# Key and value projections in 32-column matmuls, and one context load moved in the SyncE queue of a perceiver block

## The chip, the core and the metric

The kernel runs on one core of a Trainium2 chip. The metric is device time in microseconds (us) of one execution. TensorE is called PE here, VectorE DVE, ScalarE ACT, GpSimd POOL and SyncE SP; PEld is the row of the profile in which PE's weight loads stand.

## The reference, cut to what matters

Three blocks follow one another: a cross attention of 64 queries over a context of 1601 rows for each of 32 batches, a gated linear attention with a feed forward network, and a slot network. The change touches only the first:

```python
q = (query @ Wq + bq).reshape(B, Nq, H, D).transpose(0, 2, 1, 3)        # B=32, Nq=64, H=16, D=8
k = (key_value @ Wk + bk).reshape(B, Nkv, H, D).transpose(0, 2, 1, 3)   # Nkv=1601, 96 -> 128 channels
v = (key_value @ Wv + bv).reshape(B, Nkv, H, D).transpose(0, 2, 1, 3)
attn = softmax(clip(einsum('bhqd,bhkd->bhqk', q, k) * scale))
x = einsum('bhqk,bhkd->bqhd', attn, v).reshape(B, Nq, Cq) @ Wo + bo
```

## The kernel before, in words

**The loop.** Batches are worked in pairs, an even one (u = 0) and an odd one (u = 1). One pair is one pass j of a hardware loop; the first and the last of the 16 passes are written out, the 14 between them are the loop (`pe_body`, called in the `tensor` block). A pass has 13 steps k. A batch's 1601 context rows are 13 blocks: 12 of 128 rows and one of 65. In a step PE does, in this order:

- the scores of two blocks (`pe_scores`, L460): 16 f16 matmuls of 64 rows, two row halves side by side, into banks 0 to 3;
- one or two turns of projections for coming batches (`pe_next`). `TURNS` gives the turns t of each step: t = 0 to 3 in steps 0 to 3 are values of the odd batch, t = 4 to 7 in steps 4 to 6 keys of the next even batch, t = 8 to 11 in steps 7 to 9 keys of the next odd batch, t = 12 to 15 in steps 10 to 12 values of the next even batch. A key turn (`pe_keys`, L341) is one f32 matmul, the 96 x 128 weights `x_wk` against 512 context columns (the fourth chunk has 65); a value turn (`pe_values`, L348) is four f32 matmuls with a context block of 96 x 128 as the weights and the 128 columns of `x_wv` moving (the fourth turn has one block of 65);
- in steps 1 and 3 a gather of the previous pair (`pe_gather`, L403): four full 128 x 128 f32 matmuls;
- the products with the values of two blocks (`pe_pv`, L428, called PV below): 16 f32 matmuls whose weights are 32 columns wide; head pair h writes to the 32 partitions of column group h % 4.

An f32 matmul stands in the trace as two passes, each a LDWEIGHTS and a MATMUL. So a value turn of four blocks has 8 of each, a key turn 2, a step's PV 32.

**Who else works on a pass.** ACT turns each block of scores into probabilities (L497); the scores of a block wait until the exponential of the block two before has read its banks, and PV waits for its block's exponential. DVE copies the projections out of banks 6 and 7: keys as two f16 parts (L357, L359), values (L395). A turn waits for the copy of the turn two before.

**The queue of SP.** All transfers of the loop are issued by SP, in the order of `turn_in`: wait for turn 3, load the context of the next odd batch (`load_context`, L732); for each of the two batches wait for its key pieces, store them to `k_turn` (L370, 6 transfers), wait for the stores, bring them back stacked (L379, 12 transfers); then wait for turn 15, the last that reads the even batch's context, and load the context of the even batch after the next (L732 again). The first key turn of a batch waits for its context, scores of blocks 0, 4 and 8 for the stacked piece.

Of the kernel before, what the change touches and what calls it, by code (L numbers as in the profile page):

```python
# [20 lines left out]
P = 128  # L21
# [70 lines left out]
def perceiver(nc, x_t, ctx_t, w_a, w_b, out_t):  # L92
    with ExitStack() as stack:
# [20 lines left out]
        def w(name):  # L114
            a, col, rows, cols = WHERE[name]
            return (WA, WB)[a][0:rows, col:col + cols]
# [9 lines left out]
        def chunk(buf, c):  # L126
            return buf[:, c * CH:(c + 1) * CH]
# [3 lines left out]
        def carve(cols):  # L131
            used[0] += cols
            assert used[0] <= 14 * TOK
            return arena[:, used[0] - cols:used[0]]
# [4 lines left out]
        ctx_sb = [carve(NKV)[0:CKV, :] for _ in range(2)]  # L139
# [48 lines left out]
        s = Signals()  # L188
# [3 lines left out]
        PE, V, A, G = nc.tensor, nc.vector, nc.scalar, nc.gpsimd  # L192
        eps = sb("eps", [P, 1])
        ps = PS
# [141 lines left out]
        def turn(j, i):  # L336
            return 2 * UNITS * j + AHEAD + i

        def pe_keys(u, c, bank):
            k0, n = KCH[c]  # L340
            return PE.matmul(ps[:, bank, 0:n], w("x_wk"), ctx_sb[u][:, k0:k0 + n], start=True, stop=True)  # L341

        def pe_values(u, g, bank):

            for i in range(4 * g, min(4 * g + 4, NB)):
                k0, n = KBL[i]
                o = (i - 4 * g) * P
                mm = PE.matmul(ps[0:n, bank, o:o + P], ctx_sb[u][:, k0:k0 + n], w("x_wv"), start=True, stop=True)  # L348
            return mm

        def dve_keys(dve, c, bank, stacked, high):
# [14 lines left out]
        def store_keys(queue, u, piece):  # L366
            c, k0, k1 = K_PIECES[piece]

            for half in range(2):
                queue.dma_start(k_turn[u, half].rearrange("a p k -> p a k")[:, :, k0:k1],  # L370
                                k_parts[64 * half:64 * half + 64, :, k0:k1]).then_inc(k_stored[piece], 16)

        def stack_keys(queue, u, piece):
            c, k0, k1 = K_PIECES[piece]
            for half in range(2):
                rows = k_turn[u, half].rearrange("a (x g) k -> (a x) g k", g=4)[:, :, k0:k1]
                for c in range(2):
                    at = 64 * half + 32 * c
                    queue.dma_start(k_stack[u][at:at + 32, :, k0:k1], rows).then_inc(k_stacked[piece], 16)  # L379

        def store_queries(queue):
            for half in range(2):
                queue.dma_start(q_turn[half].rearrange("a p t -> p a t"), q_parts[64 * half:64 * half + 64, :, :])\
                    .then_inc(s["q_stored"], 16)

        def stack_queries(queue, half):
            rows = q_turn[half].rearrange("a (x g) t -> a x (g t)", g=4)
            for c in range(4):
                at = 64 * half + 16 * c
                queue.dma_start(q_stack[at:at + 16, :, :].rearrange("p g t -> p (g t)"), rows[c // 2])\  # L390
                    .then_inc(s["q_stacked"], 16)
# [47 lines left out]
        def pe_next(pe, j, t):  # L439

            keys, u, c = turn_part(t)
            if keys and c == 0:
                pe.wait_ge(ctx_in[u], 16 * (j + 2))
            pe.wait_ge(s["turn_out"], turn(j, t) + 1)
            mm = pe_keys(u, c, 6 + t % 2) if keys else pe_values(u, c, 6 + t % 2)
            mm.then_inc(s["turn_ps"], 1)
# [92 lines left out]
        def g_load(sp, b):  # L539
            sp.wait_ge(s["g_ctx_free"], b + 1)  # L540
            sp.dma_start(ctx_sb[0], ctx_t[bass.ds(b, 1), :, :].rearrange("a c k -> (a c) k")).then_inc(s["g_ctx"], 16)
# [163 lines left out]
        @block.sync  # L705
        def _(sp):
            sp.dma_start(WA[:, :], w_a).then_inc(s["wa_in"], 16)
            sp.dma_start(ctx_sb[0], ctx_t[0, :, :]).then_inc(ctx_in[0], 16)
            sp.dma_start(X[:, :], x_t).then_inc(s["x_in"], 16)
            sp.dma_start(ctx_sb[1], ctx_t[1, :, :]).then_inc(ctx_in[1], 16)  # L710
            for piece, (c, k0, k1) in enumerate(K_PIECES):
                sp.wait_ge(s["turn_out"], c + 1 + 2)
                store_keys(nc.sync, 0, piece)
            for piece in range(3):
                sp.wait_ge(k_stored[piece], 16 * K_STORES)
                stack_keys(nc.sync, 0, piece)
            sp.wait_ge(s["q_low"], NC)
            store_queries(nc.sync)
            sp.wait_ge(s["q_stored"], 32)
            stack_queries(nc.sync, 0)  # L720
            sp.dma_start(WB[:, :], w_b).then_inc(s["wb_in"], 16)
            sp.wait_ge(s["turn_ps"], 8)
            sp.dma_start(ctx_sb[0], ctx_t[2, :, :]).then_inc(ctx_in[0], 16)
            for piece, (c, k0, k1) in enumerate(K_PIECES):
                sp.wait_ge(s["turn_out"], 8 + c + 1 + 2)
                store_keys(nc.sync, 1, piece)
            for piece in range(3):
                sp.wait_ge(k_stored[piece], 2 * 16 * K_STORES)
                stack_keys(nc.sync, 1, piece)

            def load_context(b, u):
                sp.dma_start(ctx_sb[u], ctx_t[bass.ds(b, 1), :, :].rearrange("a c k -> (a c) k"))\  # L732
                    .then_inc(ctx_in[u], 16)

            def turn_in(j, last=False):
                sp.wait_ge(s["turn_ps"], turn(j, 3) + 1)
                load_context(2 * j + 3, 1)
                for u in range(2):
                    for piece, (c, k0, k1) in enumerate(K_PIECES):
                        sp.wait_ge(s["turn_out"], turn(j, 4 + 4 * u + c) + 3)  # L740
                        store_keys(nc.sync, u, piece)
                    for piece in range(3):
                        sp.wait_ge(k_stored[piece], 16 * K_STORES * (2 * j + 3 + u))
                        if piece == 0:
                            sp.wait_ge(s["score_ps"], NB * (2 * j + 1 + u))
                        stack_keys(nc.sync, u, piece)
                if not last:
                    sp.wait_ge(s["turn_ps"], turn(j, 15) + 1)
                    load_context(2 * j + 4, 0)

            with sp.Fori(0, HALF - 2) as j:
                turn_in(j)
            turn_in(HALF - 2, last=True)
            sp.wait_ge(s["flag_ready"], 1)
            f = sp.value_load(flag[0:1, 0:1])
            with sp.If(f < P):
                with sp.Fori(0, B) as b:
                    g_load(sp, b)

            sp.wait_ge(s["gla_step"], 2 + 3 * NC)  # L760
            for k in range(4):
                for a in range(3):
                    sp.dma_start(v_stack[k][32 * a:32 * a + 32, :], v_parts[a][32 * k:32 * k + 32, :])\
                        .then_inc(s["v_stacked"], 16)
            for c in range(NC):
                sp.wait_ge(s["final"], c + 1)
                sp.dma_start(out_t[:, c * CH:(c + 1) * CH], chunk(AT, c)).then_inc(s["out_done"], 16)
            sp.wait_ge(s["out_done"], 16 * NC)
# [38 lines left out]
        def _(pe):  # L807
# [5 lines left out]
            for i in range(4):  # L813
                pe.wait_ge(s["turn_out"], i + 1)
                pe_keys(0, i, 6 + i % 2).then_inc(s["turn_ps"], 1)
# [4 lines left out]
            for i in range(4, 8):  # L820
                pe.wait_ge(s["turn_out"], i + 1)
                pe_values(0, i % 4, 6 + i % 2).then_inc(s["turn_ps"], 1)
# [590 lines left out]
```

## Time and profile before

| | |
|---|---|
| median of 3 runs | 972.8 us (972.22 to 973.64) |
| profiled execution, its own time | 971.03 us |
| its span, first to last instruction | 969.2 us |
| mean granted clock of TensorE | 0.944 |
| PE busy, MATMUL records | 857.2 us (88%), 12430 |
| ACT busy, DVE busy | 514.4 us, 487.6 us |

The attention loop takes the first 640 us of the span; in 40 equal slices PE is at 90% or more from the fourth to the 26th. What follows, gated linear attention and slots, is not touched.

The trace is read with views that group instructions by line, that give them in order of time with neighbours of one kind merged (start, duration, engine, line, count, and in brackets the idle time before them with what ended it), and that give each engine's busy time in a stretch.

### The profile page before, as it was taken

What the parts mean: (1) busy time and instruction counts of PE and PEld (TensorE: products, weight loads), DVE (VectorE), ACT (ScalarE), POOL (GpSimd) and SP (SyncE); (2) the same over time, 40 slices, a digit from 0 to 9 for tenths busy, and PEclk for the clock granted to TensorE, in tenths of its full rate; (3) what the DMA queues carried; (4) which work ended last, traced back from release to release, by engine and by line L of the source; (5) the groups of instructions that cost most, each with busy time, mean ns of one, the idle gap of its engine ahead of it and who ended that gap; (6) DMA issues with size and microseconds to landing.
All of it is one profiled execution on the core that took longest, in us unless ns stands there. A gap on an engine that the chain in (4) does not pass through costs nothing.

```text
span 969.2 us, 29763 instructions
## 1 busy us (share of the span) xinstructions
PE 857.2 (88%) x12430; PEld 594.4 (61%) x12430; DVE 487.6 (50%) x788; ACT 514.4 (53%) x571; POOL 91.9 (9%) x70
## 2 busy tenths in 40 slices
PE   6559999999999999999999999969675679976977
PEld 4345776777777777777777777746221245456366
DVE  4504445345345345345445445228499754354564
ACT  1136776777777777777777777833400041241622
POOL 2000000000000000000000000000055520000000
PEclk9669999999999999999999999989888799997989
DMA  7698677886887786786786786400200000000001
GB/s 201 111 270 199 160 171 155 179 178 153 176 178 156 173 182 155 173 182 156 172 182 156 171 185 154 103 3 1 65 0 1 1 1 0 1 1 0 1 1 44
DMA packets 88692, 110.29 MB, mean 114 GB/s; under 512 B 10192, under 2 KB 83920, under 8 KB 88272
## 3 DMA queue, kind: packets, MB, share of 16 engines
q1 hardware_dynamic: 88528, 108.73, 49.6%
q10 hardware_dynamic: 128, 1.05, 0.9%
q8 instruction: 27, 0.44, 0.2%
q14 instruction: 9, 0.07, 0.0%
HBM read 79.83 MB, written 28.33 MB: 112 GB/s over the span
## 4 chain that ended last, share of the span: by engine, by line
PE 72%; DVE 14%; DMA 6%; issue 3%; SPq 3%; ACT 1%; DVEq 0%; ACTq 0%
PE PS L428 20%; PE PS L460 11%; PE PS L341 11%; PE PS L348 10%; DVE arena L1182 4%; PE PS L233 3%; DMA k_turn<-arena 3%; DVE arena L1174 3%; PE PS L403 3%; PE PS L640 2%; DMA arena<-ctx_t 2%; SPq L379 2%; PE PS L241 2%; PE PS L220 2%; PE PS L880 1%
## 5 line engine op out<-in xcount | busy, mean ns | idle before, releaser
L497 ACT ACTIVATE arena<-PS 128x1024 f32<-128x1024 f32 (+1 forms) x416 | 402.5, 1021 | 174.4 <-PE PS L460 173.8
L428 PE MATMUL PS<-arena 128*32 128x128 f32 x6656 | 226.4, 276 | 0.0
L428 PEld LDWEIGHTS PS<-arena 128*32 128x32 f32 x6656 | 170.3, 109 | 63.1 <-ACT arena L497 44.6
L395 DVE COPY arena<-PS 128x512 f32<-128x512 f32 (+1 forms) x128 | 74.1, 589 | 210.0 <-PE PS L348 210.0
L460 PE MATMUL PS<-arena 64*128 64x128 f16 (+1 forms) x3328 | 135.6, 219 | 21.1 <-issue 18.5
L460 PEld LDWEIGHTS PS<-arena 64*128 64x128 f16 (+1 forms) x3328 | 97.9, 97 | 64.0 <-issue 49.5
L357 DVE TENSOR_SCALAR arena<-PS,WA 128x512 f16<-128x512 f32 (+1 forms) x128 | 81.0, 633 | 100.7 <-PE PS L341 100.7
L341 PE MATMUL PS<-arena,WA 96*128 96x512 f32 (+1 forms) x256 | 119.2, 571 | 10.8 <-DMA arena<-ctx_t 10.2
L348 PE MATMUL PS<-WA,arena 96*128 96x128 f32 (+1 forms) x832 | 123.4, 291 | 1.6 <-DVE QT L1107 1.6
L348 PEld LDWEIGHTS PS<-WA,arena 96*128 96x128 f32 (+1 forms) x832 | 100.6, 190 | 14.0 <-DVE QT L1107 2.5
L409 POOL TENSOR_TENSOR arena<-arena,WA 128x512 f16<-128x512 f32 x32 | 33.3, 1043 | 571.8 <-PE PS L428 519.7
L359 DVE SCALAR_TENSOR_TENSOR arena<-PS,WA,arena 128x512 f16<-128x512 f32 (+1 forms) x128 | 81.4, 636 | 4.5
L341 PEld LDWEIGHTS PS<-arena,WA 96*128 96x128 f32 x256 | 42.7, 197 | 42.8 <-issue 25.8
L1031 ACT COPY arena<-PS 128x512 f32<-128x512 f32 x4 | 2.2, 587 | 83.0 <-PE PS L665 83.0
L640 PE MATMUL PS<-arena,WB 128*128 128x512 f32 x96 | 42.9, 596 | 2.0 <-DVE arena L1191 1.4
L1182 DVE TENSOR_TENSOR_SCAN arena<-arena 128x2048 f32<-128x2048 f32 x8 | 39.3, 4912 | 0.3
L233 PE MATMUL PS<-stat,back 128*128 128x128 f32 x224 | 28.2, 288 | 10.9 <-DVE stat L273 5.5
L665 PE MATMUL PS<-arena,WB 128*128 128x512 f32 x32 | 23.3, 865 | 15.7 <-DVE arena L630 15.4
L233 PEld LDWEIGHTS PS<-stat,back 128*128 128x128 f32 x224 | 27.1, 202 | 12.3 <-DVE stat L273 6.4
L665 PE MATMUL PS<-AT,WB 128*128 128x512 f32 x32 | 22.2, 823 | 14.0 <-DVE AT L630 13.0
L403 PE MATMUL PS<-arena,WB 128*128 128x128 f32 x256 | 33.7, 274 | 0.5 <-DVE arena L533 0.5
L640 PEld LDWEIGHTS PS<-arena,WB 128*128 128x128 f32 x96 | 17.7, 190 | 23.7 <-issue 18.1
(182 smaller groups left out, 696.6 us busy)
## 6 DMA issues: line engine op xcount, KB each, us to landing
arena<-k_turn SPq DMA_DIRECT2D x256, 128.0 KB, 3.5
arena<-ctx_t SPq DMA_DIRECT2D x32, 600.4 KB, 5.5
arena<-k_turn SPq DMA_DIRECT2D x128, 144.2 KB, 4.0
k_turn<-arena SPq DMA_DIRECT2D x128, 128.0 KB, 3.0
k_turn<-arena SPq DMA_DIRECT2D x64, 144.2 KB, 2.9
WB<-w_b SPq DMA_DIRECT2D x1, 4106.5 KB, 27.4
arena<-arena SPq DMA_DIRECT2D x12, 128.0 KB, 2.4
X<-x_t SPq DMA_DIRECT2D x1, 1024.0 KB, 7.2
```

The source lines that it names most:

```text
L233: mm = PE.matmul(ps[:, bank, k * n:(k + 1) * n], matrix[:, at:at + P], stats[:, 0:n], start=True, stop=True)
L341: return PE.matmul(ps[:, bank, 0:n], w("x_wk"), ctx_sb[u][:, k0:k0 + n], start=True, stop=True)
L348: mm = PE.matmul(ps[0:n, bank, o:o + P], ctx_sb[u][:, k0:k0 + n], w("x_wv"), start=True, stop=True)
L357: V.tensor_scalar(hi, ps[:, bank, 0:n], bias("x_bk"), None, ALU.add).then_inc(s["k_high"], 1)
L359: V.scalar_tensor_tensor(lo, ps[:, bank, 0:n], bias("x_bk"), hi, ALU.add, ALU.subtract)\
L395: return V.tensor_copy(v_sb[u][0:rows, 4 * g:4 * g + n, :, 0:16], ps[0:rows, bank, 0:n * P].rearrange("p (n h m) -> p n h m", n=n, h=PAIRS))
L403: mm = PE.matmul(ps[:, bank, at:at + width], w(("sel_num", "sel_den")[k])[:, i * P:(i + 1) * P], o[:, i * width:(i + 1) * width], start=(i ...
L428: mm = PE.matmul(ps[32 * c:32 * c + 32, 4 + u, r * P:(r + 1) * P], v_sb[u][0:rows, i, h, :], p_sb[buf][0:rows, h * P:(h + 1) * P], start=( ...
L460: mm = PE.matmul(ps[0:rows, 2 * par + half, g * P:(g + 1) * P], k_stack[u][part, g, k0:k0 + rows], q_bd[u][part, g, :, :].rearrange("p e q ...
L497: A.activation(p_sb[P_RING[NB * u + i]][0:rows, :].rearrange("p (a n) -> p a n", a=2), ps[0:rows, 2 * par:2 * par + 2, :], ACT.Exp).then_i ...
L640: PE.matmul(ps[0:rows, banks + c, :], weight, chunk(src, c), start=True, stop=True)\
L1182: V.tensor_tensor_scan(slot(11 + v % 2), slot(7), slot(9 + v % 2), 0.0, ALU.mult, ALU.add)\
```

## The change

Each key matmul becomes four, one for every 32 output channels, each writing to its own 32 partitions of the bank. Each value matmul becomes four (three for the block of 65 rows: 32, 32 and 1), one for every 32 context rows. In `turn_in`, the wait for turn 15 and the load of the even batch's context move from behind the stacking of the odd batch's keys to ahead of it, behind the stores of those keys.

```diff
         def pe_keys(u, c, bank):
             k0, n = KCH[c]
-            return PE.matmul(ps[:, bank, 0:n], w("x_wk"), ctx_sb[u][:, k0:k0 + n], start=True, stop=True)
+            for m in range(4):
+                cols = slice(32 * m, 32 * m + 32)
+                mm = PE.matmul(ps[cols, bank, 0:n], w("x_wk")[:, cols], ctx_sb[u][:, k0:k0 + n], start=True, stop=True)
+            return mm
 
         def pe_values(u, g, bank):
 
             for i in range(4 * g, min(4 * g + 4, NB)):
                 k0, n = KBL[i]
                 o = (i - 4 * g) * P
-                mm = PE.matmul(ps[0:n, bank, o:o + P], ctx_sb[u][:, k0:k0 + n], w("x_wv"), start=True, stop=True)
+                for m in range(0, n, 32):
+                    rows = min(32, n - m)
+                    mm = PE.matmul(ps[m:m + rows, bank, o:o + P], ctx_sb[u][:, k0 + m:k0 + m + rows], w("x_wv"),
+                                   start=True, stop=True)
             return mm
...
                         sp.wait_ge(s["turn_out"], turn(j, 4 + 4 * u + c) + 3)
                         store_keys(nc.sync, u, piece)
+                    if u == 1 and not last:
+                        sp.wait_ge(s["turn_ps"], turn(j, 15) + 1)
+                        load_context(2 * j + 4, 0)
                     for piece in range(3):
                         sp.wait_ge(k_stored[piece], 16 * K_STORES * (2 * j + 3 + u))
                         if piece == 0:
                             sp.wait_ge(s["score_ps"], NB * (2 * j + 1 + u))
                         stack_keys(nc.sync, u, piece)
-                if not last:
-                    sp.wait_ge(s["turn_ps"], turn(j, 15) + 1)
-                    load_context(2 * j + 4, 0)
```

## Rows read from the trace of the kernel before

**Rows 1.** The page, part 1: busy time of each engine over the span.
```profile
PE 857.2 (88%) x12430; PEld 594.4 (61%) x12430; DVE 487.6 (50%) x788; ACT 514.4 (53%) x571; POOL 91.9 (9%) x70
```

**Rows 2.** One pass: PE, PEld, DVE, ACT, POOL busy (x), PEclk, DMA share, GB/s.
```profile
247.43:283.60 36.17, 36.17 (x719) 27.20 (x712) 17.25 (x32) 26.48 (x28) 2.09 (x2) 1.00 0.77 170
```

**Rows 3.** In order of time, PE, steps 5 and 6: key turns.
```profile
263.04 1.13 PE L341 MATMUL PS<-arena,WA 96*128 96x512 f32 x2
...
264.10 1.08 PE L428 MATMUL PS<-arena 128*32 128x128 f32 x32
...
265.11 0.64 PE L460 MATMUL PS<-arena 64*128 64x128 f16 x16
...
265.68 1.29 PE L341 MATMUL PS<-arena,WA 96*128 96x512 f32 x4
...
266.91 1.08 PE L428 MATMUL PS<-arena 65*32 65x128 f32 x32
```

**Rows 4.** In order of time, PE, steps 11, 12 and 0: value turns.
```profile
242.51 0.64 PE L460 MATMUL PS<-arena 64*128 64x128 f16 x16
...
243.08 1.16 PE L348 MATMUL PS<-WA,arena 96*128 96x128 f32 x8
...
244.17 1.08 PE L428 MATMUL PS<-arena 128*32 128x128 f32 x32
...
245.75 1.38 PE L348 MATMUL PS<-WA,arena 96*128 96x128 f32 x10
...
247.06 1.08 PE L428 MATMUL PS<-arena 128*32 128x128 f32 x32
248.07 0.46 PEld L460 LDWEIGHTS PS<-arena 64*128 64x128 f16 x16 [0.20 <-issue]
```

**Rows 5.** In order of time, step 1: a value turn with a gather behind it.
```profile
251.31 1.16 PE L348 MATMUL PS<-WA,arena 96*128 96x128 f32 x8
...
252.31 1.06 PE L403 MATMUL PS<-arena,WB 128*128 128x128 f32 x8
...
253.29 1.08 PE L428 MATMUL PS<-arena 128*32 128x128 f32 x32
```

**Rows 6.** In order of time, ACT, the same steps 11 and 12.
```profile
242.96 1.93 ACT L497 ACTIVATE arena<-PS 128x1024 f32<-128x1024 f32 x2 [0.73 <-PE PS L460]
...
244.93 1.28 ACT L497 ACT_TABLE_LOAD   x1
...
246.22 1.94 ACT L497 ACTIVATE arena<-PS 128x1024 f32<-128x1024 f32 x2
```

**Rows 7.** In order of time, SP's queue over one pass, and the next pass's load.
```profile
270.36 7.70 SPq L379 DMA_DIRECT2D arena<-k_turn  x12
278.19 3.94 SPq L370 DMA_DIRECT2D k_turn<-arena  x6
282.81 7.64 SPq L379 DMA_DIRECT2D arena<-k_turn  x12
290.71 3.97 SPq L732 DMA_DIRECT2D arena<-ctx_t  x2
```

**Rows 8.** Issues of the context load, line L732: time to landing.
```profile
DMA to landing us min/median/max: 4.2/5.5/6.1
```

**Rows 9.** In order of time, PE, step 4: first key turn of the even batch.
```profile
260.39 1.12 PE L341 MATMUL PS<-arena,WA 96*128 96x512 f32 x2
```

**Rows 10.** In order of time, PE, idle in the first and third pass.
```profile
84.38 1.13 PE L341 MATMUL PS<-arena,WA 96*128 96x512 f32 x2 [2.26 <-DMA arena<-ctx_t]
...
151.89 1.12 PE L341 MATMUL PS<-arena,WA 96*128 96x512 f32 x2 [1.66 <-DMA arena<-ctx_t]
```

**Rows 11.** DMA queues: the whole run, 100 to 160 us, and 160 to 600 us.
```profile
q8 instruction: 27, 0.44, 0.2%
...
q8 instruction: 6, 0.10, 0.7%
...
q1 hardware_dynamic: 65733, 74.61, 77.7%
```

## The prediction, on record before the changed kernel ran

> **What bounds the kernel now.** I read the page's busy times first, then one pass of the loop, then that pass in order of time, and last the queue of SP. PE is busy 857.2 of 969.2 us, ACT 514.4 [rows 1]. A pass takes 36.17 us and in it PE has no idle time at all, ACT 9.7 us of it, at a granted clock of 1.00, the higher of its two levels [rows 2]. So whatever shortens PE's stream shortens the pass, until something else is late. The reader is to see in the stream [rows 3, 4] that each kind of matmul follows the other without a gap, but not without a cost.
>
> **What the projections cost.** A value turn of 8 passes takes 243.08 to 244.17, 1.09 us; one of 10 passes takes 245.75 to 247.06, 1.31 us [rows 4]. Two more passes cost 0.22, so a pass is 0.11 and 8 of them 0.88; 0.21 us of each turn is paid once. Rows 5 say the same: 8 value passes and 8 gather passes, 251.31 to 253.29, are 1.98 us, 0.89 more than 8 alone, so between two full-width kinds nothing is paid, and 0.20 is paid for the whole. It is the first weights' load, which nothing covers, and the drain before the 32-column PV. I split it in halves of 0.10. A key turn passes 512 columns twice, four times the 128 of a value pass: 2 x 4 x 0.11 = 0.88 as an estimate, against 1.06 measured (263.04 to 264.10) [rows 3], so again 0.2 beside the streaming. I take 0.19.
>
> PV is the model of the new form. 32 passes in 32 columns take 1.01 us (264.10 to 265.11) [rows 3]. Four column groups side by side are 8 rounds of 0.11, 0.88, and 0.13 is left for the change to the 64-row scores. So four passes of 32 columns cost what one of 128 does, and the first load is almost hidden.
>
> **Part 1, the projections.** Each pass becomes four in four groups, as many columns streamed as before. Nothing is gained inside the stream. What goes is the 0.2 at the two ends, as projections and PV are then of one kind: a key turn saves 0.19, a value turn 0.21. A pass of the loop has 6 key turns of 512 columns, 1.14 us, and 6 value turns with four blocks. One of these, in step 1, has a gather behind it [rows 5], so five save 1.05. The turns of 65 columns or rows always stand next to something: keys of 65 columns cost 1.23 - 1.06 = 0.17 for two passes now (265.68 to 266.91) [rows 3] and two rounds of 0.11 at most then. I take nothing for them, between a loss of 0.05 and a gain of 0.06 (if a round lasts 65/128 of 0.11). In steps 1 and 3 the full-width gather stands between projections and PV: the turn wins 0.10 in front and pays a drain and a naked load, 0.20 by the split above, between it and the gather. That is 0.10 lost twice, 0.20. Sum on PE: 1.14 + 1.05 - 0.20 = **2.0 us a pass**.
>
> The added instructions: 76 + 24 logical matmuls, 200 passes, on the 719 MATMUL records of a pass [rows 2]. They are issued in the cover of the streaming, as PV's 32 in 1.01 us are; if that cover failed, the round would be longer than 0.11 (rivals).
>
> **What is late next on ACT.** The chain is scores, exponential, and the same banks' scores two blocks on. ACT starts step 11's pair at 242.96, loads a table for 1.28 us at 244.93 and ends step 12's pair at 246.22 + 1.94 = 248.16 [rows 6]. PE starts step 11's scores at 242.51 and step 0's at 248.07 [rows 4]; half of a step's scores later, some 0.28, it needs that end, at 248.35, so it has 0.2 us to spare. Two value turns shortened by 0.21 each bring PE there at 247.93, too early by 0.23 plus the signal, whose time no row shows; I take 0.3. All other steps have one pair of 1.94 in 2.45 or more. So 0.3 us of the 2.0 comes back: **1.7 a pass**.
>
> DVE (17.25 of 36.17 [rows 2]) copies a turn in at most 1.5 us per 2.4 us step. It is covered.
>
> **Part 2, the load.** Now: the even batch's context is issued at 290.71, after the 12 stacking transfers of 282.81 and 7.64 us [rows 7], though turn 15 ends at 245.75 + 1.38 = 247.13 in the pass before, at 283.30 in this one [rows 4]. It lands 4.2 to 6.1 us after issue, median 5.5 [rows 8]: 296.2. It is needed at 260.39 + 36.17 = 296.56 [rows 2, 9]. So 0.36 us is all that the pass can lose before this load binds; part 1 alone would not get its 1.7. Moved: the odd keys' stores end at 282.13 [rows 7], SP then waits for turn 15, near 283.2, and issues the load 7 us earlier. Behind this new wait stand the 12 stackings alone; they start near 283.7 instead of 282.81 and end at 291.4, before turn 3 releases the next load. Their first piece is needed by the scores of step 5, which start 0.57 before the keys of 263.04 + 36.17, at 298.6 [rows 3]. Four issues of 0.64 are 2.6 us, so with a landing like the load's it is there at 283.7 + 2.6 + 5.5 = 291.8, and at 297.9 even if it waits out the whole context load, 6.1 us. PE being 0.9 us sooner there makes that worst case a draw; the usual one has 5 us to spare. The even batch's stacked keys start at 270.36 [rows 7] and by the same sum are there at 279.1 at the latest; step 12's scores need them 0.57 before 245.75 + 36.17, at 281.3 [rows 4], then 1.2 earlier: covered.
>
> In the third pass PE idles 1.66 us for this same load [rows 10]; that goes. In the first it idles 2.26 us until 84.38, for the odd batch's load, which the change doesn't move [rows 10]. What PE saves before 84.38 is only waited longer, so I count nothing there, and one clock dip more or less as noise.
>
> **The sum.** 14 passes of the loop x 1.7 = 23.8; the first pass from step 7 on, 3 key and 3 value turns, 1.2; the last pass, whose later steps wait for ACT, 0.3; the third pass's idle time 1.7. Together 27.0 us. The profiled execution took 971.0, so it would take 944.0; the median of the runs is 1.8 above it, so I forecast **946 us**.
>
> **Rivals.**
> *The drain stays.* If 96 or 32 rows of weights beside PV's 128 count as another kind, only the 0.10 in front of each turn goes: 12 x 0.10, less 0.20, 1.0 a pass. ACT takes nothing then: 14 + 2.7 saved, 956. Against it: the 96-row values and the 128-row gather join without a gap [rows 5]. Chance 0.12.
> *The load still binds.* If it lands no earlier, because the wait for turn 15 or other transfers hold it, a pass can lose 0.36 and the 0.6 that three shorter key turns give to SP's own start: 14 x 0.9 + 1.5 = 14, 959. The 7 us speak against it. Chance 0.05.
> *PE's code no longer stays.* Slower. Each pass repeats 1431 records of PE and PEld [rows 2] and will repeat 1831. Packets of instructions, 16 KB each, come in during the second pass and none from 160 to 600 us: only the data queue is left there [rows 11]. So the code is held between passes now. If 400 more don't fit, each pass fetches its start again behind the jump back. A fetch costs at least its packet time, 0.2% of 16 engines' span by 27, 1.1 us, and at most a landing of 6.1 [rows 8]. It decides from 1.7 us a pass: at a middle 3.6 the gain is gone and 14 x 1.9 = 27 more comes on, less 3.2 kept outside the loop: 996. For it: the growth of 28%. Chance 0.05. The Trainium skill, "Runtime: NRT & Kernel Launch", section "Instruction fetch mechanics", gives PE 128 KiB, 2048 instructions, refilled in 16 KiB blocks, and says that a taken branch out of the held window stalls on a fetch; by that figure 1831 and some register operations still fit, barely, and the forecast stands.
> *The groups don't overlap at 512 columns.* Eight passes of 0.44 in a row are 3.5 a key turn for 1.06, 2.4 x 96 = 235 us more, 1200. PV overlaps at 128 columns [rows 3]. Chance 0.02.
>
> **How the numbers follow.** The forecast has 0.72, the two smaller gains 0.17, the two losses 0.07; 0.04 is for a change that nets nothing. Within 0.2% is 1.9 us, about what a measurement here tells from no change. Low end: no ACT wait, the 65s gaining: 14 x 2.15 + 3.5 = 34, 938. High end: up to the load rival with 2 us of clock dips, 961. Faster 0.90, same 0.03, slower 0.07.
>
> **What would show it.** Right: 15,630 MATMUL records (12430 + 3200); a pass of 34.5 us with PE still never idle but 0.3 before step 0; a value turn's start to PV's at 0.88 to 0.91, a key turn's at 0.88, gather steps longer by 0.1; SP's load ahead of the second dozen of stackings; no 1.66 idle. Wrong: instruction packets all through the loop, turns still at 1.0 and more, idle at step 4 or 5 for a transfer, or PE waiting for ACT in every step.

## The result, and the profile after

The changed kernel takes 1054.7 us (median of 4 runs, 1041.2 to 1063.1) against 973.2 for the kernel before; the ratio is 1.080, 95% interval [1.073, 1.086]. The slowest of the four executions counts as one in a slow state and is left out of the ratio. It is 81 us slower, where 27 us faster were forecast. The profiled execution took 1041.2 us, its span is 1039.4.

The page, after: PE's busy time and records, the granted clock in 40 slices, and the queue of instruction packets.

```profile
PE 868.8 (84%) x15630; PEld 602.0 (58%) x15630; DVE 487.7 (47%) x788; ACT 514.2 (49%) x571; POOL 91.9 (9%) x70
PEclk9569999999789798898998978998978888998989
q8 instruction: 149, 2.44, 1.1%
```

PE does hardly more than before [rows 1], with the 15,630 records that were forecast. What is new is idle time, a clock that falls again and again in the loop, and 149 instruction packets of 16 KB instead of 27 [rows 11]. The stretches view, 160 to 600 us, after (columns: PE, PEld, DVE, ACT, POOL busy, PEclk, DMA share, GB/s):

```profile
160.00:600.00 440.00, 392.01 (x9586) 295.51 (x9582) 182.54 (x328) 280.23 (x287) 22.95 (x22) 0.91 0.68 151
```

The DMA queues of the same stretch, after (packets, MB, share of 16 engines):

```profile
q8 instruction: 95, 1.56, 1.6%
```

Before, this stretch had no such packet [rows 11] and a pass had no idle time at a clock of 1.00 [rows 2]. From the first even key turn of the third pass (154.7 us) to that of the fifteenth (658.5) twelve passes take 42.0 us each, so the stretch holds 10.5 of them: 48 of its 440 us are idle, 4.6 a pass, the clock is 0.91 on average, and there are 9 packets a pass.

Inside a pass the steps are as forecast. In order of time, after, a key step and a value step:

```profile
243.51 0.64 PE L466 MATMUL PS<-arena 64*128 64x128 f16 x16
244.08 1.06 PE L343 MATMUL PS<-arena,WA 96*32 96x512 f32 x8
244.97 1.06 PE L434 MATMUL PS<-arena 128*32 128x128 f32 x32
245.96 0.64 PE L466 MATMUL PS<-arena 64*128 64x128 f16 x16
...
251.71 1.08 PE L353 MATMUL PS<-WA,arena 96*32 96x128 f32 x32
252.61 1.06 PE L434 MATMUL PS<-arena 128*32 128x128 f32 x32
```

A key turn takes 0.89 us to PV's start (1.06 before [rows 3]), a value turn 0.90 (1.09 before [rows 4]), and both steps 2.45. The loss sits in one place, where the pass ends and PE's program jumps back. The same view, further on:

```profile
255.69 1.12 PE L434 MATMUL PS<-arena 128*32 128x128 f32 x31
260.14 1.04 PE L466 MATMUL PS<-arena 64*128 64x128 f16 x16 [3.33 <-issue]
261.11 1.93 PE L353 MATMUL PS<-WA,arena 96*32 96x128 f32 x32
262.81 1.93 PE L434 MATMUL PS<-arena 128*32 128x128 f32 x32
266.48 1.04 PE L466 MATMUL PS<-arena 64*128 64x128 f16 x16 [1.73 <-DMA arena<-k_turn]
```

PE is idle for 3.33 us before step 0, with "issue" as the reason: nothing that the profile shows is awaited. Then the same PV as above takes 1.93 instead of 1.06. The next stretches by time say why (same columns):

```profile
260.00:273.00 13.00, 11.13 (x168) 9.06 (x168) 1.38 (x2) 3.88 (x4) 0.00 (x0) 0.50 0.89 170
273.00:279.00 6.00, 6.00 (x162) 4.90 (x156) 2.21 (x5) 3.88 (x4) 0.00 (x0) 0.99 0.18 35
```

For 13 us the clock is at its lower level, 1.2 GHz; ahead of it stands the idle time. The second wait, 1.73 us, is put down to stacked keys. They had been issued from 243.56 on and such a transfer lands in some 4 us, so I read it as a second wait for code. In a later pass the same wait has no transfer as its reason. In order of time, after:

```profile
438.48 0.64 PE L466 MATMUL PS<-arena 64*128 64x128 f16 x16 [1.84 <-issue]
```

From 160 to 600 us the first wait is there at each of the eleven jumps, 3.2 to 3.7 us; the second is over 1 us in four of the passes. A pass is 7.2 us longer than the 34.8 us of the same work without fetches (e7, below): 4.6 of it is the idle time, and the rest goes by the low clock.

### The profile page after: what moved, and what is told of

The parts are those of the page before. It is cut to its first block, busy times and chain, and to the rows that moved or that the text cites. A ratio compares the mean times of both kernels' runs of the same rounds, so it can differ in the third digit from the quotient of the medians.

```text
span 1039.4 us, 36163 instructions
## 1 busy us (share of the span) xinstructions
PE 868.8 (84%) x15630; PEld 602.0 (58%) x15630; DVE 487.7 (47%) x788; ACT 514.2 (49%) x571; POOL 91.9 (9%) x70
## 3 DMA queue, kind: packets, MB, share of 16 engines
q8 instruction: 149, 2.44, 1.1%
## 4 chain that ended last, share of the span: by engine, by line
PE 60%; DVE 17%; issue 9%; ACT 5%; DMA 5%; SPq 4%; ACTq 0%; DVEq 0%
PE PS L434 13%; PE PS L343 9%; PE PS L466 9%; PE PS L353 8%; DVE arena L1188 4%; PE PS L409 4%; ACT arena L503 4%; PE PS L233 3%; DVE arena L1180 3%; DMA k_turn<-arena 3%; SPq L385 3%; PE PS L646 2%; DVE arena L365 2%; DVE arena L363 2%; PE PS L241 2%
## 5 line engine op out<-in xcount | busy, mean ns | idle before, releaser
L434 PE MATMUL PS<-arena 128*32 128x128 f32 x6656 | 240.9, 284 | 0.4 <-issue 0.4
L434 PEld LDWEIGHTS PS<-arena 128*32 128x32 f32 x6656 | 197.5, 114 | 43.3 <-issue 36.9
L466 PE MATMUL PS<-arena 64*128 64x128 f16 (+1 forms) x3328 | 144.5, 228 | 76.7 <-issue 70.3
L466 PEld LDWEIGHTS PS<-arena 64*128 64x128 f16 (+1 forms) x3328 | 104.2, 101 | 124.7 <-issue 95.5
L353 PE MATMUL PS<-WA,arena 96*32 96x128 f32 (+1 forms) x3264 | 132.3, 303 | 5.5 <-issue 2.1
L343 PE MATMUL PS<-arena,WA 96*32 96x512 f32 (+1 forms) x1024 | 111.4, 531 | 9.4 <-DMA arena<-ctx_t 7.5
L353 PEld LDWEIGHTS PS<-WA,arena 96*32 96x32 f32 (+1 forms) x3264 | 96.2, 120 | 23.8 <-issue 7.6
L343 PEld LDWEIGHTS PS<-arena,WA 96*32 96x32 f32 x1024 | 24.3, 111 | 47.7 <-DVE arena L365 19.2
L409 PE MATMUL PS<-arena,WB 128*128 128x128 f32 x256 | 40.2, 305 | 0.5 <-DVE arena L539 0.5
L409 PEld LDWEIGHTS PS<-arena,WB 128*128 128x128 f32 x256 | 33.9, 207 | 7.3 <-issue 6.5
```

The source lines that it names most:

```text
L343: mm = PE.matmul(ps[cols, bank, 0:n], w("x_wk")[:, cols], ctx_sb[u][:, k0:k0 + n], start=True, stop=True)
L353: mm = PE.matmul(ps[m:m + rows, bank, o:o + P], ctx_sb[u][:, k0 + m:k0 + m + rows], w("x_wv"), start=True, stop=True)
L409: mm = PE.matmul(ps[:, bank, at:at + width], w(("sel_num", "sel_den")[k])[:, i * P:(i + 1) * P], o[:, i * width:(i + 1) * width], start=(i ...
L434: mm = PE.matmul(ps[32 * c:32 * c + 32, 4 + u, r * P:(r + 1) * P], v_sb[u][0:rows, i, h, :], p_sb[buf][0:rows, h * P:(h + 1) * P], start=( ...
L466: mm = PE.matmul(ps[0:rows, 2 * par + half, g * P:(g + 1) * P], k_stack[u][part, g, k0:k0 + rows], q_bd[u][part, g, :, :].rearrange("p e q ...
```

## Experiments

A packet holds 16 KB (2.44 MB by 149). The Trainium skill, "Runtime: NRT & Kernel Launch", section "Instruction fetch mechanics", counts such a block as 256 instructions, and I take that as the unit. In the kernels below `head_slot` n asks for the loop's first instruction on place n of a block; no trace shows the place itself. "Reach" is how far the loop's last instruction lies behind the 7 x 256 = 1792 instructions that begin with the block of 256 in which the loop starts. Lengths of bodies are counted in the compiled program: 1475 before, 1875 after. The expectations of e12 and e16 give 1772 and 1820, one too many: e16 has 15,182 MATMUL records against 15,630 of the full change, 28 fewer in each of 16 passes, and with as many weight loads less its body has 1875 - 56 = 1819; e12, with 14,798, has 1771. Packets are those of the instruction queue from 160 to 600 us, which is some 10 to 13 passes.

**e1, no jump back.**

```diff
-            with pe.Fori(1, HALF - 1) as j:
+            for j in range(1, HALF - 1):
                 pe_body(pe, j)
```

> The changed kernel with the 14 looped passes of TensorE written out one behind the other, so that no branch jumps back; the matmuls, their order and the load's place stay. Theory (the code of a pass no longer stays with the engine, and each jump back waits for a fetch): the idle time of 3.3 us before step 0 and the low clock behind it go, instruction packets go on all through the loop but ahead of need, a pass takes 34 to 35 us, and the run 940 to 955 us. Rival (the idle time and the low clock come from the moved load or from the 32-column matmuls themselves): a pass stays near 41 us and the run at 1040 to 1060 us.

Measured: 963.3 us, ratio 0.991 [0.988, 0.994]. The 3.3 us of idle time and the low clock are gone; the passes take 34.9 us at first and 35 to 37 later. It is 8 us over the range expected here, and 17 more than forecast for the change. Waits of PE, 160 to 600 us (total, times, longest), e1:

```profile
PE PS L434 <- issue: 4.7, 6, 1.4
```

Waits for "issue" remain, at any place in the pass. I read them as code that comes in all the time (87 packets) and isn't always ahead of need. The main loss belongs to the jump, not to the 32-column work.

**e2, the old work in a longer body.**

```diff
-            with pe.Fori(1, HALF - 1) as j:
+            with pe.Fori(1, HALF - 1, 2) as j:
                 pe_body(pe, j)
+                pe_body(pe, j + 1)
```

> The kernel before, its matmuls and load untouched, with two passes of TensorE written into the body of its loop, which then turns 7 times instead of 14: 2950 instructions in the body instead of 1475. Theory (code size): instruction packets in every turn, an idle time of 3 us or more and a stretch of low clock at each of the 7 jumps, so some 20 to 45 us more than before, 993 to 1018 us. Rival: the work is the same, 973 us within 2.

Measured: 1052.8 us, ratio 1.079 [1.071, 1.087]: as slow as the changed kernel, with not one matmul changed. It is 35 us more than I gave it. Its waits of PE, 160 to 600 us (total, times, longest), hold a term that the expectation lacked:

```profile
PE PS L341 <- DMA arena<-ctx_t: 17.1, 5, 4.2
PE PS L460 <- issue: 16.9, 5, 3.6
PE PS L348 <- issue: 5.7, 5, 1.6
```

Each jump costs 3.4 + 1.1 us with "issue" as the reason, read as waiting for code. In the second pass of each body 3.4 us more go for the context, whose load is in its old place.

**e3 and e4, one half of part 1 each, the load moved in both.** In e3 `pe_values`, in e4 `pe_keys` is that of before.

> The keys in 32-column matmuls and the moved load, the values as before: 1571 instructions in the body. Theory (code size, with a limit between 1475 and 1875): if 1571 are held, 6 key turns save 0.19 us each, 1.14 us a pass, and with the 1.7 us idle time of the third pass and the first pass's keys the run is 19 us faster, 954 us; if they are not held, 1010 us or more. Rival (the moved load does the harm): slower than 973 us by the most part of the 80 us. Rival (the 32-column projections do it, in proportion to their number): the same sign as the change, 990 us or more.

> The values in 32-column matmuls and the moved load, the keys as before: 1779 instructions in the body. Theory (code size): if held, 5 value turns save 0.21 us and the two gathers cost 0.2, less 0.3 for ScalarE, some 0.6 us a pass, 961 us; if not held, the idle time at each jump is back and the run takes 1030 us or more. The limit lies between these bodies or above. Rival (harm in proportion to 32-column projections): slower than 973 by more than with the keys alone.

Measured: keys 956.1 us, ratio 0.984 [0.981, 0.987], one packet, a pass of 35.22 us. Values 1085.0, ratio 1.115 [1.111, 1.120], 87 packets: slower than the whole change, with fewer instructions. So neither the moved load nor the number of 32-column matmuls does the harm. That the shorter body fares worse than the longer already says that length isn't all.

**e5 and e6, the loop's place chosen.** Both start the loop on a multiple of 256:

```diff
-            with pe.Fori(1, HALF - 1) as j:
+            with nc.Fori(1, HALF - 1, 1, engines=OrderedEngineSet([nc.tensor.engine]), head_slot={nc.tensor.engine: 0}) as j:
```

e6 is e4 with this. e5 is the change with it and with full width where 32 columns seemed to gain nothing:

```diff
             k0, n = KCH[c]
+            if n < CH:
+                return PE.matmul(ps[:, bank, 0:n], w("x_wk"), ctx_sb[u][:, k0:k0 + n], start=True, stop=True)
...
-                for m in range(0, n, 32):
-                    rows = min(32, n - m)
+                wide = P if g == 3 or u == 1 and g == 1 else 32
+                for m in range(0, n, wide):
+                    rows = min(wide, n - m)
```

> The changed kernel cut back where 32 columns gain nothing: 32-column matmuls only in the 6 key turns of 512 columns and in 5 value turns of a pass (not before a gather, not for the block of 65), which makes the body 1787 instructions, and the loop's first instruction placed on a multiple of 256. Theory (what is held is whole blocks of 256 instructions, seven of them, 1792): no fetch from 160 to 600 us, a pass of 36.2 - 6 x 0.19 - 5 x 0.21 + 0.3 = 34.3 us, the run 942 us (938 to 948). Rival (the limit is a number of instructions between 1571 and 1779): idle time at each jump back and 1040 us or more.

> The kernel with the values alone in 32-column matmuls (1779 instructions in the body, 1085 us as it stood), with one thing changed: the loop's first instruction is placed on a multiple of 256, so that the body covers 7 blocks of 256 instead of 8. Theory (blocks): no fetch from 160 to 600 us and 961 us, 120 less for the placement alone. Rival (number of instructions): as before the placement, 1075 to 1095 us.

Measured: e5 952.2 us, ratio 0.981 [0.977, 0.984]; e6 967.4, ratio 0.994 [0.991, 0.997], 6 more than expected. The values alone went from 1085 to 967 us by the place of their loop. But e5's pass is 34.91 us, not 34.3. In order of time, e5:

```profile
240.50 1.45 PE L357 MATMUL PS<-WA,arena 96*32 96x128 f32 x34
241.87 1.08 PE L438 MATMUL PS<-arena 128*32 128x128 f32 x32
...
259.71 1.07 PE L346 MATMUL PS<-arena,WA 96*32 96x512 f32 x8
260.70 0.44 PE L343 MATMUL PS<-arena,WA 96*128 96x65 f32 x2
261.07 1.08 PE L438 MATMUL PS<-arena 65*32 65x128 f32 x32
```

A step with two widths of weights takes 1.37 and 1.36 us for its turns, where full width took 1.31 [rows 4] and 1.23 [rows 3]. The "free" places were where the ends are paid again.

Measured: 951.7 us, ratio 0.981 [0.977, 0.986]; a pass is 34.77 us. The stretches view from 160 to 600 us, e7, columns as above:

```profile
160.00:600.00 440.00, 434.14 (x11476) 328.30 (x11466) 214.86 (x386) 332.23 (x340) 26.04 (x25) 1.00 0.84 177
```

The DMA queues of the same stretch, e7:

```profile
q8 instruction: 3, 0.05, 0.1%
```

The 1875 instructions of the changed kernel, with the hint added, and nearly nothing fetched, where the expectation had the packets going on; the stretch's clock is 1.00.

So a body of this length can be held whole. What was lost is not for want of room alone.

**e8 and e10, part 2.** e8 is e3 with the load in its old place; e10 is the kernel before with only the load moved.

```diff
+                    if u == 1 and not last:
+                        sp.wait_ge(s["turn_ps"], turn(j, 15) + 1)
+                        load_context(2 * j + 4, 0)
                     for piece in range(3):
...
-                if not last:
-                    sp.wait_ge(s["turn_ps"], turn(j, 15) + 1)
-                    load_context(2 * j + 4, 0)
```

> The keys in 32-column matmuls, the values as before, and the context load in its old place behind the stackings. The same with the load moved took 956.1 us, its pass 35.22 us. Theory (the load had 0.36 us to spare and part of its chain shrinks with the key turns): TensorE idles at step 4 for the context in every pass, which then takes 35.3 to 35.8 us, and the third pass keeps its 1.7 us of idle time: 959 to 966 us. Rival (the place of the load is worth nothing in the loop): 956 to 958 us.

> The kernel before with nothing but the context load moved. Theory: the pass stays at 36.17 us, as its load was in time, and the idle time of 1.7 us in the third pass goes: 971 us beside 972.7, within the noise. Rival (the load in its new place holds up the stackings behind it): 980 us or more.

Measured: e8 962.7 us, ratio 0.989 [0.985, 0.993], its passes 35.2 to 35.8 us, with the context awaited in some of them. Waits of PE, e8:

```profile
PE PS L343 <- DMA arena<-ctx_t: 1.8, 5, 0.5
```

e10 969.2 us, ratio 0.996 [0.994, 0.997]; its pass is 36.17 as before, and the second and third pass, 40.05 and 37.90 us before, take 38.6 and 36.2. Beside the shorter key turns the moved load is worth some 5 to 7 us (e8 against e3). Alone, the medians differ by 4 us, but the two traces put only 1.1 of it into the attention: the first key turn of the fifteenth pass starts at 586.10 us before and at 584.97 in e10, as what lies ahead of the second pass took longer in e10. The rest of the 3.9 us between their spans arises behind it, where nothing was changed.

**e9, the theory of seven blocks.** By e1 to e6 I held that seven blocks of 256 are kept. e9 is e3 with `head_slot` 232.

> The kernel with the keys alone in 32-column matmuls (1571 instructions in the body, 956.1 us), with one thing changed: the loop's first instruction is placed 232 behind a multiple of 256, so that the body reaches into an eighth block (232 + 1571 = 1803, over 1792). Theory (seven blocks of 256 are held): fetches in every pass, idle time of 3 us and more at each jump back, low clock behind it, 1030 to 1080 us. Rival (a limit by the number of instructions, or anything in the work itself): 956 us.

Measured: 955.9 us, one packet. The theory fell in this form: this body, which reaches 11 instructions into an eighth block, is held.

**e11 and e12, better versions.** e11 is e7 with the turns before a gather in full width; e12 has no hint, slot 0 and all values of turns 0, 1 and 3 in full width.

```diff
# e11
+                wide = P if u == 1 and g in (1, 3) else 32
# e12
+                wide = P if u == 1 and g != 2 else 32
```

> The changed kernel with the hint of the jump back, and with the values of the odd batch's turns 1 and 3, behind which a gather stands, in full width: 1820 instructions in the body. Theory (each kind's change between turn and gather costs 0.1 us): a pass of 34.77 - 0.2 = 34.5 us and, with the first pass alike, 947 to 949 us beside 951.7. Rival (the change of kind costs nothing there): 951.7 us.

> No hint; all key turns and the values of turns 2 and 12 to 15 in 32-column matmuls, 1772 instructions from a multiple of 256, seven blocks. Theory: nothing fetched in the loop; against the keys alone (35.22 us) four value turns save 0.21 us each and ScalarE takes 0.15 back, 34.5 us a pass, 945 to 949 us. It differs from the cut-back version at 34.91 us in that no turn mixes widths; if mixing costs nothing, as that version's estimate had it, this one takes 34.9 us too.

Measured: e11 945.6 us, ratio 0.971 [0.970, 0.973], a pass of 34.47; e12 950.8, ratio 0.976 [0.973, 0.978], a pass of 34.68. e11 is the fastest version found, 28 us faster than before.

**e13 to e17, the place.** The full change at slots 0, 232 and 160; e11's turns without the hint at slot 0; the values alone at slot 96.

> The changed kernel in full, 1875 instructions in the body, with one thing changed: the loop's first instruction on a multiple of 256. Theory A (eight blocks of 256 are held, 2048, and the body as it stood reached into a ninth because of where it began): nothing fetched from 160 to 600 us, a pass of 34.7 us as with the hint, 948 to 953 us. Theory B (a limit between 1779 and 1875 instructions, whatever the place): idle time at each jump back, 1040 us or more.

> The same with the first instruction 232 behind a multiple of 256, so that it ends at 232 + 1875 = 2107, in a ninth block. Theory A: fetches, idle time and low clock in every pass, 1040 to 1060 us. Theory B: 1040 us or more here too, so that only the pair with the run before tells. If both take about 950 us, the place within the blocks is not what matters.

> The same, 160 behind a multiple of 256: it ends at 2035, just inside the eighth block. Theory A with all eight blocks usable to the end: 948 to 953 us. If the fetcher needs the block ahead before the jump is taken, the end of the eighth block already calls the ninth: 1040 us.

> The version with the two turns ahead of the gathers in full width, 945.6 us with the hint, now without the hint and with the loop's first instruction on a multiple of 256, 1820 instructions. Theory A: held without a fetch, 34.5 us a pass, 945 us within 2. Theory B: 1040 us if the limit lies below 1820.

> The kernel with the values alone in 32-column matmuls, 1779 instructions, held at slot 0 (967.4 us) and fetched in every pass where the compiler left it (1085 us), now with its first instruction 96 behind a multiple of 256: it ends at 1875, as far into the eighth block as the full change did from slot 0. Theory (how far the body reaches into the eighth block decides, not its length): fetches in every second pass, as there, idle time of 4 to 5 us and a pass of some 41 and 35.7 us by turns, 1000 us within 10. Rival (length decides, and 1779 is short enough wherever it is placed by hand): 967 us. Rival (any start but the multiple of 256 is bad): 1070 us or more.

Measured, ordered by reach, with those of above whose place is known:

| run | slot + body | reach | packets | us |
|---|---|---|---|---|
| e12 | 0 + 1771 | none | 2 | 950.8 |
| e6 | 0 + 1779 | none | 0 | 967.4 |
| e5 | 0 + 1787 | none | 2 | 952.2 |
| e9 | 232 + 1571 | 11 | 1 | 955.9 |
| e16 | 0 + 1819 | 27 | 54 | 990.6 |
| e13 | 0 + 1875 | 83 | 56 | 993.6 |
| e17 | 96 + 1779 | 83 | 52 | 1012.3 |
| e15 | 160 + 1875 | 243 | 90 | 1069.8 |
| e14 | 232 + 1875 | 315 | 88 | 1093.5 |

The ratios are 1.018 [1.013, 1.022] for e16, 1.019 [1.015, 1.023] for e13, 1.041 [1.039, 1.043] for e17, 1.100 [1.094, 1.106] for e15 and 1.122 [1.118, 1.126] for e14. Neither theory of e13 held; its 994 us lies between them, and e16's 945 was missed as well. e14 came out 33 us above its range, e15 at 30 above the second of its two values, e17 within 3 of its range. In e13 and e16 the packets come in nearly every second pass. In order of time, PE around three jumps back, e13:

```profile
218.34 0.64 PE L467 MATMUL PS<-arena 64*128 64x128 f16 x16
...
257.38 1.03 PE L467 MATMUL PS<-arena 64*128 64x128 f16 x16 [4.52 <-issue]
...
297.93 0.75 PE L467 MATMUL PS<-arena 64*128 64x128 f16 x16 [4.49 <-issue]
```

These are the first scores behind each jump. Nothing is awaited behind the first and 4.5 us behind the next two. Over the whole stretch there are six such waits, of 4.4 to 4.9 us, in 11.5 passes; the passes take 34.8 to 35.1 and 40.5 to 42.2 us by turns, and two long ones follow each other once, here. The DMA queues of one long pass, 252 to 293 us, e13:

```profile
q8 instruction: 9, 0.15, 1.8%
```

In the short pass from 334 to 370 us there is none. So a pass that fetches brings in nine blocks, one more than the eight in which the body lies, and not only its start. e17 has 36.0 and 42.3 by turns with a body 96 instructions shorter than e13's at the same reach. So the place decides for a given body, and the reach puts all nine in order: none or 11, held; 27 and 83, fetched in nearly every second pass; 243 and 315, in every pass. That 11 is still held rests on e9 alone, whose body is also the shortest by 200 instructions, so length may have a part there. One body of 1779 instructions took 967, 1012 and 1085 us at three places.

## Why the prediction was wrong

The forecast was 946 us, the result 1054.7. The step that failed is the sentence on the added instructions: "They are issued in the cover of the streaming". They are, within a pass; but the code they make longer must also be there behind the jump back. That was the third rival, "PE's code no longer stays", with a chance of 0.05. Packets all through the loop, which it named as its sign, are there.

Its chance was small because I asked only whether the body's length fits, and not where the loop starts. By the same section of the Trainium skill PE holds 2048 instructions. The hinted run agrees, as its body stays; but a body that ends at 2035 is fetched in every pass (e15), so here the measurement decides, and fitting isn't enough. The section also says that a jump out of the held window stalls for a block, and the 3.33 us agree with that.

Its price was too low too: 996 us. It had each pass fetch its start again, for 3.6 us. The wait at the jump is that, 3.2 to 3.7 us, but the whole body is fetched, 9 packets a pass, a second wait follows in some passes, and the clock falls behind the idle time. Per pass that is 7.2, not 3.6; with 7.2 in its sum the rival comes to 1047. The forecast's range, up to 961, left this rival out altogether.

**Part 1**, by its own steps. The key turn was to save 0.19 us; it saves 0.17, and PV to scores 0.02 more. The value turn was to save 0.21; it saves 0.19 and 0.02 likewise. The turns of 65 were priced at nothing: two key turns together take 1.00 (246.53 to 247.53 in the trace) instead of 1.23, so 0.06 more than the 0.17 of the turn of 512. The two gathers were to lose 0.20; e7 against e11 says 0.30, 34.77 to 34.47. ScalarE was to take 0.3 back; step 0's scores in e7 start 0.89 us before the values, where those of step 11 took 0.57 [rows 4], so 0.32. e7, in order of time:

```profile
205.49 0.96 PE L467 MATMUL PS<-arena 64*128 64x128 f16 x16
206.38 1.08 PE L354 MATMUL PS<-WA,arena 96*32 96x128 f32 x32
```

"It is covered", of DVE, was wrong by a little: behind a step with two key turns, PE starts the next turn 0.17 us late, in steps 7 and 10, and the releaser is DVE's copy. e3, in order of time:

```profile
235.90 0.64 PE L463 MATMUL PS<-arena 64*128 64x128 f16 x16
236.64 1.16 PE L351 MATMUL PS<-WA,arena 96*128 96x128 f32 x8
```

0.74 us from scores to turn instead of 0.57. Waits of PE's weight load, e3, 160 to 600 us, name the copy:

```profile
PEld PS L351 <- DVE arena L362: 3.6, 13, 0.3
```

That is why keys alone save 0.95 a pass and not 1.14. In all the 32-column form is worth 36.17 - 34.77 = 1.40 us a pass where 1.7 was forecast.

**Part 2** did what it said: a pass with shorter key turns would wait for the old load now and then (e8). Its worth outside the steady passes was put at 1.7 us, for the third pass. In e10 the third pass gains 1.7 and the second 1.4, but what lies ahead of them takes longer, and 1.1 us is left in the fifteenth pass; whether that loss comes from the moved load isn't shown. In the changed kernel this is hidden under the losses.

The other rivals: no drain stays between projections and PV, and the groups overlap at 512 columns, as the 0.89 us of a key turn show. The load no longer binds: from 160 to 600 us PE never waits for the context in e7.

What stays open. Why a reach of 27 makes every second pass fetch, and 243 every pass, was not measured. A fetcher that reads on past the end of the loop, and puts the blocks behind it in the place of the loop's first, would do all of it, and a hint that sends it back instead would cure it. The ninth block of a fetching pass in e13 speaks for it, but this is argued from the table, that block and e7, not shown. Where the changed kernel itself starts in its blocks was not determined either, nor where the rest of e10's 4 us comes from.

## What to carry to other kernels

A change that multiplies instructions in a loop has a price that no busy row shows: look for instruction packets inside the loop before and after, and treat their absence before as a state that growth can end. If the loop's code comes near seven blocks of 256 instructions on TensorE, give the jump back a hint or place the loop's start, and measure both; the same matmuls took 952, 994, 1055 and 1093 us here by that alone. A step with projections in two widths took 1.36 to 1.37 us here where one width took 1.23 to 1.31 (e5), and two 32-column turns ahead of full-width gathers cost 0.30 us a pass (e7 against e11), so convert whole runs of neighbours, or none.

## What the runs showed of the hardware

- A jump back to code that is no longer held left TensorE idle for 3.2 to 3.7 us in the changed kernel and for 4.4 to 4.9 in e13. In the stretch shown its clock then stood at 1.2 GHz for 13 us, during which PV took 1.93 us instead of 1.06.
- With a hint in the loop, a body of 1875 instructions and the hint stayed: 3 packets in 440 us against 95.
- Where the body was not held, a pass that fetched brought in 9 packets of 16 KB, its whole code and a block more, and not the block behind the jump alone (e13, 252 to 293 us).
- Even with no jump at all, with code read in at one packet of 16 KB per 5 us, PE had waits with "issue" as the reason, up to 1.4 us (e1).
- Four 32-column f32 matmuls with 512 columns each run side by side: the two passes of all four took 0.89 us, where the two passes of the one full-width matmul took 1.06.
